# A graph network kernel: two fifths of one product of the dense build go to ScalarE, the record writes are spread anew, and the softmax's sums are parted 16 to 9

**Trace summary.** How to read it: one execution, slowest core, us unless ns; L and a number is a source line. 1 busy time by engine, 2 the same in 40 slices (tenths; PEclk the granted TensorE clock), 3 DMA queues, 4 the chain that set the end, 5 groups by cost and what they waited for, 6 DMA issues and landing times. The chain is left out here.

```text
span 5521.1 us, 102408 instructions
## 1 busy us (share of the span) xinstructions
PE 4295.4 (78%) x38854; PEld 2860.3 (52%) x38854; DVE 3020.7 (55%) x5994; ACT 1808.8 (33%) x4789; POOL 3902.3 (71%) x3669
## 2 busy tenths in 40 slices
PE   0955999838888888837777777669877599999997
PEld 0955888625555555512222222256676366666664
DVE  4956999626666666512222222268702377777775
ACT  0003444414444444511111111112201255555553
POOL 0576888767777777657777777558775777777774
PEclk9977999769999999955555555569887699999998
DMA  2202433245555555332222322223294322222222
GB/s 65 42 17 76 161 145 141 107 111 136 136 137 136 137 137 138 91 55 53 54 64 53 62 55 54 45 94 128 74 400 194 59 60 59 70 59 67 62 60 58
DMA packets 339734, 531.64 MB, mean 96 GB/s; under 512 B 212781, under 2 KB 239438, under 8 KB 323096
## 3 DMA queue, kind: packets, MB, share of 16 engines
q1 hardware_dynamic: 209353, 312.02, 17.2%
q0 software_dynamic: 128512, 212.56, 15.9%
q10 hardware_dynamic: 1386, 0.58, 0.0%
HBM read 413.06 MB, written 112.10 MB: 95 GB/s over the span
## 5 line engine op out<-in xcount | busy, mean ns | idle before, releaser
L217 POOL DMA_INDIRECT edge_rows<-edge_rec,slot x825 | 853.7, 1035 | 413.7 <-issue 222.3
L2670 POOL DMA_INDIRECT one_src_rows<-one_rows,win_src x882 | 861.4, 977 | 298.4 <-issue 268.5
L2370 POOL DMA_INDIRECT head_src_rows<-head_rows,win_src x882 | 846.9, 960 | 290.1 <-issue 254.8
L3390 POOL DMA_INDIRECT slot_far<-far_rows,slot_rec x882 | 853.9, 968 | 277.7 <-issue 268.5
L3574 DVE TENSOR_TENSOR slot_z<-slot_ps_rep,slot_hid 128x384 f32<-128x384 f32 x1176 | 573.8, 550 | 300.2 <-PE slot_ps_rep L3433 300.2
L1905 PE MATMUL dense_ps_made<-dense_cell,dense_row 128*128 128x250 f32 x2500 | 545.1, 378 | 18.2 <-DVE dense_row L1874 10.8
L2390 PE MATMUL head_ps_m<-ident,head_src_rows 128*128 128x128 f32 x1764 | 355.4, 288 | 217.5 <-DMA head_src_rows<-head_rows,win_src 215.4
L1905 PEld LDWEIGHTS dense_ps_made<-dense_cell,dense_row 128*128 128x128 f32 x2500 | 467.2, 190 | 95.9 <-ACT dense_full L1919 35.2
L2521 DVE TENSOR_TENSOR head_pos<-head_ps_m,head_small 128x384 f32<-128x384 f32 x588 | 300.5, 553 | 370.4 <-ACT head_small L2469 355.3
L3443 PE MATMUL slot_ps_y<-slot_z,w_z 128*64 128x192 f32 x4704 | 447.6, 333 | 0.7 <-ACT slot_i L3513 0.7
L2689 PE MATMUL one_ps_m<-ident,one_src_rows 128*128 128x128 f32 x294 | 139.7, 475 | 364.6 <-DMA one_src_rows<-one_rows,win_src 364.6
(11 more groups left out here) (360 smaller groups left out, 9292.4 us busy)
## 6 DMA issues: line engine op xcount, KB each, us to landing
gcn_share<-dense_ew SPq DMA_DIRECT2D x50, 1562.5 KB, 14.2
dense_ew<-dense_full SPq DMA_DIRECT2D x25, 1562.5 KB, 5.3
dense_rel<-dense_full SPq DMA_DIRECT2D x25, 1562.5 KB, 9.0
soft_share<-dense_rel SPq DMA_DIRECT2D x25, 1562.5 KB, 6.9
head_rel_b<-win_rel SPq DMA_DIRECT2D x98, 288.0 KB
one_rel_b<-win_rel SPq DMA_DIRECT2D x98, 288.0 KB, 3.5
head_src_rows<-head_rows,win_src POOLq DMA_INDIRECT x882
one_src_rows<-one_rows,win_src POOLq DMA_INDIRECT x882
```

The source lines that it names most:

```text
L217: pool.indirect_dma_start(self.edge_rows, bass.IndirectOffsetOnAxis(ap=self.slot[:, t:t + 1], axis=0), self.edge_rec[:, t, :], None, bound ...
L2370: pool.indirect_dma_start(src_rows[:, s, t, :], None, rows, bass.IndirectOffsetOnAxis(ap=core.win_src[:, w, t:t + 1], axis=0)).then_inc(ro ...
L2670: pool.indirect_dma_start(src_rows[:, s, t, :], None, core.one_rows[t % GROUPS % 2], bass.IndirectOffsetOnAxis(ap=core.win_src[:, w, t:t + ...
L3390: pool.indirect_dma_start(far[:, s, t, :], None, core.far_rows, bass.IndirectOffsetOnAxis(ap=rec[:, w % RECS, t, 0:1], axis=0)).then_inc(r ...
```

**Starting point.**

- time, median of 3: 5534.3 us (5531.05 to 5537.19)
- the profiled execution: 5522.95 us, span 5521.1 us
- busy: PE, DVE, ACT, POOL: 4295.4, 3020.7, 1808.8, 3902.3 us
- record writes (L217): x825, 853.7 us busy, mean 1035 ns; 413.7 us idle before them
- start of one record write to the next: 1.49 us in counting (to about 348 us), 1.29 us later
- build, first to last product: 484.4 to 1039.4 us
- a group of the build on DVE: L1864 1.45, L1871 1.46, L1874 1.48 us
- the same on POOL: L1888 2.28 us, and one or two record writes
- products of the build: PE x2500, 545.1 us busy
- softmax sums (L2027): PE x1250, 291.6 us busy in 25 chunks
- softmax, per chunk: mask 3.41, shift 3.41, maximum 3.40 us on DVE; exponential 2.81 us on ACT
- softmax, turn of a maximum to the next: 3802.97 to 3815.80 us
- first tables: last record write, next stage's first transfer: ends 1166.6, starts 1187.5 us
- first tables: last group of stores issued on SP: 1144.19 to 1174.33 us

**Computes.**

```python
h = relu(layernorm(x)); x = x + gatv2(gelu(gatv2(h, 4 heads)), 1 head)
h = relu(layernorm(x)); x = x + attention(h, edge_type)     # softmax over the edges of a target
h = relu(layernorm(x)); x = x + two rounds of weighted mean (edge_weight)
h = relu(layernorm(x)); x = x.at[src].add(tanh(pair(h[src], h[dst], basis) @ ii_W + ii_b))
```

**Modification.**

- `dense_build`: of the five images of a group, GpSimd makes the relation product for three; ScalarE makes the other two (two halves each, so four of ten) for the next group, between its copies, one image behind each of the first two copies. A new semaphore `scaled` says that they are made; VectorE and TensorE wait for it too. GpSimd issues two record writes in every group instead of two and one in turn (250 instead of 188).
- `put_edges`: counting 4 x 28 instead of 4 x 35, records 5 instead of 15, first tables 45 instead of 75. The last tables take what is left: 68 instead of 62.
- `dense_softmax`: TensorE's sums of a chunk are parted 16 and 9 instead of 13 and 12.

```diff
-                core.put_edges(pool, 15)
+                core.put_edges(pool, 5)
...
-    GROUPS, SLOTS, BANKS = NT // WN, 3, 5
+    GROUPS, SLOTS, BANKS, MINE = NT // WN, 3, 5, 2
...
                             v.wait_ge(shared, c * GROUPS + (g - 1))
+                            v.wait_ge(scaled, c * GROUPS + (g - 1))
...
-                    shape = [P, 2, WN, CELLS]
+                    shape = [P, 2, WN - MINE, CELLS]
...
-                    pool.tensor_tensor(cell[n % SLOTS][:, :, :, 1, :], same[:, n % 2, :, :, :],
-                                       weight[:, c % 2, :, g * WN:(g + 1) * WN].unsqueeze(3).to_broadcast(shape),
+                    pool.tensor_tensor(cell[n % SLOTS][:, :, MINE:, 1, :], same[:, n % 2, :, MINE:, :],
+                                       weight[:, c % 2, :, g * WN + MINE:(g + 1) * WN].unsqueeze(3).to_broadcast(shape),
                                        ALU.mult).then_inc(shared, 1)
-                    core.put_edges(pool, 2 - n % 2)
+                    core.put_edges(pool, 2)
...
+                            pe.wait_ge(scaled, c * GROUPS + (g + 1))
                             pe.wait_ge(shared, c * GROUPS + (g + 1))
...
+                def weigh(s, n, g, w):
+
+                    for half in range(2):
+                        mul = act.activation(cell[n % SLOTS][:, half, w, 1, :], same[:, n % 2, half, w, :], ACT.Copy,
+                                             scale=weight[:, s, half, g * WN + w:g * WN + w + 1])
+                    if w == MINE - 1:
+                        mul.then_inc(scaled, 1)
...
+                            if w < MINE and not last:
+                                if w == 0:
+                                    act.wait_ge(same_set, c * GROUPS + (g + 2))
+                                weigh(s if g + 1 < GROUPS else 1 - s, m * GROUPS + g + 1, (g + 1) % GROUPS, w)
...
-    RINGS, TERMS, MIDDLE = 4, 3, NT // 2 + 1
+    RINGS, TERMS, MIDDLE = 4, 3, 16
...
-                    lambda pool: core.put_edges(pool, 75))
+                    lambda pool: core.put_edges(pool, 45))
...
-                        core.put_edges(pool, 35)
+                        core.put_edges(pool, 28)
```

More of the change, by code:

```diff
@@ L1837, in dense_build @@
         own = st.bank("own")[:, 0:2 * 3 * 2 * NT].rearrange("p (s f h w) -> p s f h w", s=2, f=3, h=2)
-        own_set, shared, same_set, ready, summed, moved = (
-            st.sem(n) for n in ("own_set", "shared", "same_set", "ready", "summed", "moved"))
+        own_set, shared, scaled, same_set, ready, summed, moved = (
+            st.sem(n) for n in ("own_set", "shared", "scaled", "same_set", "ready", "summed", "moved"))
         stored = [st.sem(f"stored{i}") for i in range(2)]
@@ L1911, in _ @@
             def _(act):
-                def body(c, s, m, q):
[L1913 to L1920, removed]
+                def weigh(s, n, g, w):
[4 more added lines that the diff above has]
+                        mul.then_inc(scaled, 1)
+                def body(c, s, m, q):
+                    for g in range(GROUPS):
+                        last = isinstance(c, int) and c == NT - 1 and g == GROUPS - 1
+                        for w in range(WN):
+                            i = g * WN + w
+                            if i == 0 and (not isinstance(c, int) or c >= 2):
+                                act.wait_ge(stored[s], (q * 3 + m // 2) * 32)
+                            act.wait_ge(summed, c * NT + i + 1)
+                            act.copy(full[:, s, 0, :].rearrange("p (l d) -> p l d", d=ET)[:, :, i * WN:(i + 1) * WN],
+                                     made[w][:, 0:CELLS].rearrange("p (d l) -> p l d", d=WN))
+                            act.copy(full[:, s, 1, i * CELLS:(i + 1) * CELLS], made[w][:, CELLS:2 * CELLS]
+                                     ).then_inc(moved, 1)
+                            if w < MINE and not last:
+                                if w == 0:
+                                    act.wait_ge(same_set, c * GROUPS + (g + 2))
+                                weigh(s if g + 1 < GROUPS else 1 - s, m * GROUPS + g + 1, (g + 1) % GROUPS, w)
+                act.wait_ge(same_set, 1)
+                for w in range(MINE):
+                    weigh(0, 0, 0, w)
                 chunks(act, body)
```

**Forecast.** The prediction took GpSimd's record writes to end counting and VectorE to bound the build. Its terms, -31 - 6 - 3 + 5 = -35 us, gave 5499 us, range 5482 to 5514.

**Effect.** Change in run time: -0.73%.

The changed kernel takes 5492.2 us (median of 4, 5489.8 to 5495.4) where the one before takes 5534.0 us beside it: a ratio of 0.9927, 95% interval 0.9915 to 0.9939, so 42 us less. Run again beside the kernel before on another occasion it took 5482.9 against 5525.3 us, a ratio of 0.9924 (0.9907 to 0.9940): again 42 us.

What follows compares the result with a forecast made beforehand.

Steps and rivals of the forecast that it cites:

- Counting, forecast -31: End of counting: 28 writes a batch instead of 35 let the stage end with VectorE, at about 353 instead of 383.8.
- Records, forecast -6: Records stage: gathers start behind fifteen writes though their data lands earlier; ten writes fewer give 6 us.
- Build, forecast 0: Build: VectorE has no gap at 4.4 us a group; GpSimd's lighter product only makes room for the second write; zero gain.
- The strongest way to a slower kernel: Build: ScalarE's products late by half a microsecond in 125 groups cost 63 us, ending at 5562; chance of slower 0.03.
- First tables, forecast 0: First tables: they end with SyncE's stores, issued until 1174.3, after the last write, so fewer writes gain zero.
- Softmax, forecast at most -3: Softmax: the loop over two chunks takes 25.4 us against twice 12.83 whatever the parting, so 3 us gained at most.
- Last tables, forecast +5: Last tables: six more writes at 1.29 us, less the 4.8 us of a stage's end, lose about 5 us.

Runs made afterwards that it cites:

- the changed one's second trace: No further edit: the changed kernel profiled again on the later occasion, where it took 5482.9 us against 5525.3 us for the kernel before.

**Why the prediction was right, and where its terms were off.**

The forecast was 35 us faster, 5499 us; measured are 42 us. The main cause of the gain is the end of counting: GpSimd's writes of records ran 31 us past VectorE's work there, and with 28 instead of 35 writes a batch the next stage starts at 364.1 instead of 388.6 us, 24.5 us earlier. With 35 writes put back alone it starts at 389.3 and the kernel is 30 us faster than before instead of 42. The second cause, and the step of the forecast that failed outright, is the softmax: with nothing but the sums parted 16 and 9 the kernel before took 5507.7 instead of 5520.8 us.

- **Counting, forecast -31, came -24.5.** That GpSimd's writes ended the stage, and that 28 of them last as long as a batch, was right: they start again at 184.4, 226.6, 269.0 and 311.4 us and are over by 352.1, VectorE's work by 354.0, 0.9 us later than before. The step took for granted that VectorE would then end the stage, and that the next would follow it as quickly as it had followed GpSimd's last write, after 4.8 us. It follows VectorE's last operation after 10.0 us, since GpSimd still ends the stage: the drain that closes its part of it starts at 353.0 and takes 9.20 us, in all five traces with 28 writes a batch. With 35 it ended 2.6 us after the last write. Why it takes 9.20 us with nothing left to write was not tried.
- **Records, forecast -6, came -5.6.** The gathers wait for their own data now, which lands 4.5 us after SyncE's last issue; about 4 were assumed.
- **Build, forecast 0, came 0.1 us.** VectorE's three operations, 4.4 us, are the group in both kernels. The reading that the lighter product only makes room was right: with the whole product on GpSimd and two writes, the build grew by 43 us; without the room, as before, the kernel was 33 us slower than before for its 130 writes in the last tables. The Trainium skill, page "GPSIMD Engine Reference", section "4.1 Engine selection", puts an elementwise operation with two inputs at about twice VectorE's time on GpSimd; in this trace it is 2.28 against 1.46 us for the same 1250 elements, a factor of 1.6, so the direction agrees and the measurement decides the size.
- **The strongest way to a slower kernel, that ScalarE's products come too late, did not happen.** Its four pieces take 1.4 us a group and end about 1 us before VectorE's row, which TensorE waits for anyway.
- **First tables, forecast 0, came -2.4 to -3.1.** SyncE's stores do end the stage, but they are issued a little quicker with fewer writes beside them: the last three take 27.8 us to issue instead of 30.1, and 30.1 again with the 75 writes put back.
- **Softmax, forecast at most -3, came -13.** This step failed. In the kernel before a chunk lasts 12.85 us, one round through two engines: twelve sums on TensorE, then the shift and the next maximum on VectorE. Nine sums in place of twelve shorten that round. The forecast saw that VectorE waits about 1.2 us a chunk for the shift and rightly looked for the loop that would bind next, from one maximum over shift, exponential, GpSimd's product and all 25 sums to the maximum two chunks on. It sized that loop at 25.4 us of 25.7 available (its terms add up to 24.7; the other 0.7 it did not name), so that two chunks had 0.3 us to gain. The loop was the right one, but two of its terms were too long. The 25 sums were taken as their busy time, 11.7 us; from start to start of what follows they hold TensorE 11.3 us, as the modelled end of a product lies under the start of the next. And GpSimd's product was taken as 6.83 us, as in the chunk that was looked at, but in 12 of 25 chunks it takes 5.7 us. There the loop comes to 23.9 us, and TensorE stood 0.87 us ahead of nearly every maximum. With only the parting changed two chunks take 24.0 us there and 25.1 to 25.2 where the product is long, instead of 25.7: 1.7 us less against 0.6, so most of the 13 us comes from the chunks with the short product. The one chunk read showed only 0.3 us of that idle time, and it was among the tightest; the summed waits for the maximum, 28.2 us, of which 14 lie outside the first two chunks, bounded the gain at about 14 us and not at 3.
- **Last tables, forecast +5, came +7.** Six more writes at 1.29 us are 7.7. The forecast took 2 us off, as 7.1 us lay between the last write and the next stage where counting had 4.8; but after the change it is still 6.5 us. The stage ended with its writes before, if only by 1.3 us, and does so by 8 us now.

Summed, counting fell short by 6.5 and the last tables by 2, the softmax went 10 beyond and the first tables 2.4 to 3.1 beyond; that makes 39 us, where the spans of the kernel before and of the changed one's second trace differ by 40 and the medians by 42. That the total came so near is in part luck: the softmax's miss was hidden in it by counting's.

**What to carry to other kernels.**

Filler work that no one waits for has a price only in the stage that it ends, so count each stage's slack to its next binding engine and put the filler where the slack is: here a write cost nothing in the build once ScalarE took two fifths of a product, about a tenth of a microsecond in the first tables, and 1.2 to 1.3 us at the end of counting or of the last tables. A cut of filler in one place is a load in another, and the change moved 30 writes out of a stage that hid them: 9 us. A stage's end has its own length, too: when the writes no longer ended counting, GpSimd's drain did, and 6 of the 31 us stayed. Before a loop is said to forbid a gain, size it over all its turns by start times, not by busy times and one turn, and read the waits summed over the stage on each engine of the loop.

**What the runs showed of the hardware.**

- GpSimd's product of 125x3125 elements in the softmax takes either 5.71 or 6.8 us (6.78 to 6.86), never between. The short ones are chunks 3 to 8 and 15 to 20, counted from 0, in all eight traces. The shapes are the same. The pattern returns after 12 chunks, as do the pairs made of its four buffers for one operand and three for the other; whether the buffers' places decide was not tried.
- GpSimd's drain at the end of counting took 9.20 us in all five traces with 28 writes a batch, in which the last write was over before it began. With 35 writes a batch it stood in the queue beside the last writes, for 17.8 to 17.9 us, and ended 2.6 us after them.
- A record write holds GpSimd 1.19 us while VectorE makes the comparisons of counting, and 0.98 us from 348.2 us on in the kernel before, where the last comparison was over at 347.7 (1.49 and 1.29 us from start to start). The Trainium skill, page "GPSIMD Engine Reference", section "8. Key points", says that GpSimd shares its SBUF interfaces with VectorE and contends with some of its instructions; the trace fits that, but no run here took VectorE's work away from beside the same writes, and TensorE's products of counting end in the same microseconds.
- On ScalarE a copy of 125 elements takes 0.28 us and the product with a scale from a tile 0.41 us.
- In the softmax the mean granted clock of TensorE was 0.91 between 3668 and 3944 us before, and 0.96 in the stretch that answers to it after; 1.00 is 2.4 GHz, and a mean below it has parts at 1.2 GHz in it. In the kernel before, nearly all chunks with a mean of 0.87 are those in which TensorE had stood some 0.87 us for the maximum, while those at 1.00 had waits of 0.3 us at a time. The twelve sums between a maximum and the shift took 5.4 to 5.5 us in both kinds of chunk, so the lower mean did not lengthen them.
